# A router product with its operands exchanged, and the first routing pick moved ahead of the last group's norm

## The edit

The product takes the turned tokens as the stationary operand (128x128) and the router weights as the moving one (8 columns), 16 matmuls a group in place of 4; the logits come out with tokens on partitions. The copy by ScalarE and the four transposes back are gone. A product waits tile by tile for its copy rather than for all four. `pick(0)` and `locate(0)` move ahead of the last group's norm; `pick` copies the raw logits, and the scaling by 1 / rms moves into `below_top`.

```diff
@@ tensor: router
-                pe.wait_ge(turned_out, SOME * (g + 1))
-                at_least(pe, logit_t_out, g - 1)
-                for c in range(KC):
-                    mm = pe.matmul(logits_t[g % 2][0:E, :], rw[:, c, :], xnt[g % 2][:, c, :], start=(c == 0), stop=(c == KC - 1))
-                mm.then_inc(logit_t_full, 1)
-
-            def turn_logits(g):
-                pe.wait_ge(logit_t_out, g + 1)
                 at_least(pe, chosen_done, g - 1)
                 for t in range(SOME):
-                    tr = pe.transpose(logits[g % 2][:, t * E:(t + 1) * E], logit_t[g % 2][0:E, t * P:(t + 1) * P], ident[0:E, 0:E])
-                tr.then_inc(logit_full, 1)
+                    pe.wait_ge(turned_out, SOME * g + t + 1)
+                    for c in range(KC):
+                        mm = pe.matmul(logits[g % 2][:, t * E:(t + 1) * E], xnt[g % 2][:, c, t * P:(t + 1) * P], rw[:, c, :],
+                                       start=(c == 0), stop=(c == KC - 1))
+                mm.then_inc(logit_full, 1)
@@ scalar: logits_out(g) and its four calls are deleted
@@ vector: pick
                 dve.wait_ge(logit_full, g + 1)
-                dve.tensor_tensor(logit[:, some, :], raw, inv_rms[:, some, None].broadcast_to([P, SOME, E]), ALU.mult)
+                if g == 0:
+                    dve.wait_ge(con_in, 16)
+                    dve.wait_ge(zeroed, 3)
+                dve.tensor_copy(logit[:, some, :], raw)
@@ vector: below_top
+                dve.wait_ge(rms_done, 1)
+                dve.tensor_tensor(logit[:, some, :], logit[:, some, :], inv_rms[:, some, None].broadcast_to([P, n, E]), ALU.mult)
@@ vector: the order at the start
             dve.tensor_scalar(var[:, FIRST:NT], mv[:, FIRST:NT, 1], LN_EPS, None, ALU.add).then_inc(var_done, 1)
+            pick(0)
             dve.wait_ge(rstd_done, 1)
...
             dve.tensor_scalar(mean_sq[:, :], mean_sq[:, :], RMS_EPS, None, ALU.add).then_inc(rms_in, 1)
+            locate(0)
             for t in range(FIRST, NT):
                 dve.tensor_scalar(normed_tile(t), x_sb[:, t, :], mv[:, t, 0:1], rstd[:, t:t + 1],
                                   ALU.subtract, ALU.mult).then_inc(normed, 1)
-            dve.wait_ge(con_in, 16)
-            dve.wait_ge(zeroed, 3)
-            dve.wait_ge(rms_done, 1)
-            pick(0)
-            locate(0)
             gate_up_low(0, 0, range(CH_GU // 2))
```

More of the change, by code:

```diff
@@ L1106, in mixture_of_experts @@
         hots = ew[:, 1, NP2:NP2 + KC].rearrange("p n k d -> p (n k) d")
-        logit_t = (poly, inner)
         turn = psum("turn", [P, 2, KC, P])
@@ L1112, in mixture_of_experts @@
         logits = (logits_even, down)
-        logits_t = (gate, up)
         ranks = psum("ranks", [P, 2, SOME, E])
@@ L1118, in mixture_of_experts @@
         rw_done, turned, turned_out = sem("rw_done"), sem("turned"), sem("turned_out")
-        logit_t_full, logit_t_out, logit_full = sem("logit_t_full"), sem("logit_t_out"), sem("logit_full")
+        logit_full = sem("logit_full")
         stat, var_done, rstd_done, xn_out = sem("stat"), sem("var_done"), sem("rstd_done"), sem("xn_out")
@@ L1224, in _ @@
             load_gate_up(1, 0, range(CH_GU // 2))
-            sp.wait_ge(logit_t_full, NG - 1)
+            sp.wait_ge(logit_full, NG - 1)
             load_down(0)
@@ L1345, in _ @@
             router(0)
-            turn_logits(0)
             turn_tokens(1)
@@ L1349, in _ @@
             router(1)
-            turn_logits(1)
             turn_tokens(2)
@@ L1353, in _ @@
             router(2)
-            turn_logits(2)
             turn_tokens(3)
@@ L1358, in _ @@
             router(3)
-            turn_logits(3)
             invert(1)
@@ L1435, in tokens_out @@
                     if t % SOME == 0:
-                        at_least(act, logit_t_full, g - 1)
+                        at_least(act, logit_full, g - 1)
                     at = t % SOME * P
                     act.activation(xnt[g % 2][:, :, at:at + P], turn[:, t % 2, :, :], ACT.Copy).then_inc(turned_out, 1)
[L1440 to L1443, removed]
             def exponent(some, n):
@@ L1464, in _ @@
             tokens_out(0)
-            logits_out(0)
             tokens_out(1)
             round_gate_up(0, 0, range(CH_GU // 2))
-            logits_out(1)
             tokens_out(2)
             round_gate_up(0, 0, range(CH_GU // 2, CH_GU))
-            logits_out(2)
             exponent(EARLY, 1)
             tokens_out(3)
-            logits_out(3)
             exponent(LATE, 2)
```

## The program it belongs to

```python
x = x + _L0_xattn_ref(_layernorm(x), ctx_512, ...)
x = x + _L0_attn_ref(_layernorm(x), ...)
x = x + _L0_ffn_ref(_layernorm(x), ...)
# in _L0_ffn_ref, with 2048 tokens, F = 512, E = 8 experts, k = 2:
var = jnp.mean(jnp.square(x), axis=-1, keepdims=True)
router_input = x * rsqrt(var + 1e-06) * rsqrt(F) * router_scale
logits = jnp.einsum('gsd,de->gse', router_input, router_logits)
probs = softmax(logits)
_, choices = jax.lax.approx_max_k(logits, k=2)
# the tokens are sorted by expert; each expert's gated MLP runs on its rows;
# the two results of a token are weighted by its renormalized probs and added
```

## Baseline

| | |
|---|---|
| median of 3 runs | 1116.95 us (1116.1 to 1116.99) |
| profiled execution | 1117.42 us, span 1115.7 us |
| TensorE matmul busy | 1037.7 us, 93% of the span |
| VectorE busy | 639.3 us, 57% |
| ScalarE busy | 311.1 us, 28% |
| router stage | about 708 to 756 us of the span |
| 740 to 745 us, TensorE and VectorE busy | 2.12 us, 4.31 us |

### Profiler output for the unedited kernel

How to read it: one execution, slowest core, us unless ns; L and a number is a source line. 1 busy time by engine, 2 the same in 40 slices (tenths; PEclk the granted TensorE clock), 3 DMA queues, 4 the chain that set the end, 5 groups by cost and what they waited for, 6 DMA issues and landing times. The chain is left out here.

```text
span 1115.7 us, 24687 instructions
## 1 busy us (share of the span) xinstructions
PE 1037.7 (93%) x9672; PEld 843.5 (76%) x9673; DVE 639.3 (57%) x1163; ACT 311.1 (28%) x522; POOL 138.1 (12%) x172
## 2 busy tenths in 40 slices
PE   5879999899999999999999998866999999999993
PEld 4768888788887888878888887535878778778882
DVE  4677887664553556444555564786464666465551
ACT  4233344121121112121211111223343445255331
POOL 0000000000000000000000000201333333333431
PEclk9889999999999999999999998986999999999998
DMA  7000030001100110001100110744453664563432
GB/s 258 11 6 8 5 100 2 3 1 58 38 2 2 57 39 1 2 3 56 39 1 1 39 38 2 253 157 137 97 163 60 167 168 89 134 165 57 95 57 38
DMA packets 45122, 72.72 MB, mean 65 GB/s; under 512 B 6400, under 2 KB 14720, under 8 KB 45056
## 3 DMA queue, kind: packets, MB, share of 16 engines
q1 hardware_dynamic: 28544, 43.53, 11.6%
q0 software_dynamic: 7920, 18.76, 8.8%
q10 hardware_dynamic: 8592, 9.44, 2.7%
HBM read 53.56 MB, written 18.16 MB: 64 GB/s over the span
## 5 line engine op out<-in xcount | busy, mean ns | idle before, releaser
L739 PE MATMUL proj<-xt_hi,sa_wq_hi 128*128 128x512 f32 x256 | 101.7, 397 | 0.0
L740 PE MATMUL proj<-xt_lo,sa_wq_hi 128*128 128x512 f32 x256 | 99.8, 390 | 0.1
L741 PE MATMUL proj<-xt_hi,sa_wq_lo 128*128 128x512 f32 x256 | 99.7, 389 | 0.0
L739 PE MATMUL proj<-sa_wo_hi,sa_ot_hi 128*128 128x512 f32 x240 | 97.6, 407 | 0.0
L740 PE MATMUL proj<-sa_wo_lo,sa_ot_hi 128*128 128x512 f32 x240 | 94.3, 393 | 0.0
L741 PE MATMUL proj<-sa_wo_hi,sa_ot_lo 128*128 128x512 f32 x240 | 94.3, 393 | 0.0
L917 DVE TENSOR_TENSOR sa_qt<-proj,consts 128x512 f32<-128x512 f32 x64 | 44.1, 689 | 84.4 <-PE proj L741 84.4
L925 DVE TENSOR_TENSOR x<-proj,x 128x512 f32<-128x512 f32 x64 | 43.6, 682 | 67.5 <-PE proj L741 67.5
L1732 DVE TENSOR_TENSOR moe_at_lo<-moe_turn,moe_at_hi 128x512 fp32r<-128x512 f32 x35 | 24.1, 688 | 83.8 <-ACT moe_at_hi L1487 83.8
L735 POOL TENSOR_TENSOR rstd<-var,rsqrt_power 128x4 f32<-128x4 f32 x3 | 3.4, 1117 | 473.9 <-DVE var L966 473.9
L1381 PE MATMUL moe_gate<-moe_ew,moe_xgt_hi 128*128 128x512 f32 x140 | 57.0, 407 | 3.9 <-DVE moe_half_gelu L1713 2.2
(11 more groups left out here) (247 smaller groups left out, 2371.3 us busy)
## 6 DMA issues: line engine op xcount, KB each, us to landing
moe_gu_raw<-experts_dram SPq DMA_DIRECT2D x32, 512.0 KB, 4.1
moe_dn_raw<-experts_dram SPq DMA_DIRECT2D x16, 512.0 KB, 6.1
out_dram<-x SPq DMA_DIRECT2D x4, 1024.0 KB, 4.3
x<-x_dram SPq DMA_DIRECT2D x1, 3584.0 KB, 14.6
raw<-aq_dram ACTq DMA_DIRECT2D x3, 1024.0 KB, 5.1
raw<-ao_dram ACTq DMA_DIRECT2D x3, 1024.0 KB, 5.2
xn_dram<-x SPq DMA_DIRECT2D x3, 1024.0 KB, 12.5
raw<-xq_dram ACTq DMA_DIRECT2D x4, 256.0 KB, 6.0
```

The lines of the kernel that those rows point to most:

```text
L739: pe.matmul(out, lhs_hi, rhs_hi, start=first, stop=False)
L740: pe.matmul(out, lhs_hi, rhs_lo, start=False, stop=False)
L741: return pe.matmul(out, lhs_lo, rhs_hi, start=False, stop=last)
```

## On the chip

New time over old: 1.0068, so slower.

The changed kernel took 1123.67 us (median; 1123.02 to 1124.63) against 1116.96 us for the kernel before: ratio 1.0068, 95% interval 1.0053 to 1.0083, about 6.7 us slower. The forecast was 1115.4 us.

What follows compares the result with a forecast made beforehand. The prediction took TensorE and ScalarE to bound the router stage until the first pick, VectorE from then on. Terms 1.0 + 0.7 - 0.2 gave 1.5 us gained from 1116.96 us: 1115.4 us, range 1113.8 to 1117.2 us.

Steps and rivals of the forecast that it cites:

- one pace for all four products: Router products on TensorE: 16 products at 0.22 us for two records each, at most 3.5 us in a group.
- the estimate of 2.9 us: Router product on TensorE: estimated length in a group, below the 3.5 us bound, since fewer columns move.
- Waits that were to go: VectorE's later waits of 0.46 and 0.23 us for logits and counts were to vanish, a gain of 0.7 us.
- The earlier first pick: VectorE's first pick, with no copy and no turning back, could start near 713.9 us instead of 716.73.
- The first placing: VectorE's first placing near 716.7 us instead of 719.39, still held by the second group's turning: 2.7 us gained.
- the last group's norm, 1.91 us: VectorE work that formerly filled a wait, now behind the first placing on the path: 1.91 us of cost.
- 1.0 us of gain: About 1.0 us left from the earlier first placing after the norm's cost and a vanished wait of about 0.2 us.
- The way to the other side that was named: Router products: unhidden weight loads, 0.19 us a record, 6.1 us a group, time about 1118.5 us; no separate chance given.
- Placement of the loss: After the router stage: slot table, first gather and expert loop were to move up by the stage's 1.5 us gain.

## Looking back

### Why the prediction was wrong

**The main cause.** The router takes the tokens in four groups. For each group TensorE turns the tiles and multiplies them with the router weights (the product, now 16 matmuls, 32 records in the trace), VectorE picks two experts a token, TensorE counts them, and VectorE computes the places. The new product moves 8 columns against each 128-column weight load, and behind such products TensorE's granted clock fell from 1.00 to 0.50 (2.4 to 1.2 GHz). In the kernel before, whose products moved 512 columns, it stayed at 1.00 until the fourth group was picked. At half the clock a product took 6.82 us where the first one, at full clock, took 3.49; turns, counts and the products for the table of rows slowed with it; and VectorE, which the stage had been waiting for, came to wait for TensorE: 1.40, 2.56 and 2.26 us for logits and counts in the third and fourth groups, 6.2 us in place of 0.7. With the moving operand widened from 8 to 128 columns, and the order and number of products and weight loads kept, the kernel took 1.0003 of the time before (0.9991 to 1.0015), while the changed kernel took 1.0068 (1.0053 to 1.0083) and, measured again, 1.0052 (1.0033 to 1.0071). So the narrow operand is worth the difference of these ratios, 0.5 to 0.65%, 5 to 7 us, and the traces of both kernels show the clock as the way: with 128 columns it fell once before the fourth pick, in a pause, and came back within the next product.

The Trainium skill, on the page "TensorE: Matmul & The Clock Gate", section "What's actually happening", tells of two states of that clock, full and half, with activity releasing the throttle; this trace agrees on the levels, 1.00 and 0.50. The same section's table names idleness as what brings the half state; here the clock also fell in a stretch of 3.80 us that matmul records, with ends as the profile models them, filled without a gap, and the measurement decides.

**The step that failed: one pace for all four products.** The prediction took 0.22 us for the two records of a matmul from the count products of the kernel before, a row at full clock, and gave every group's product at most 3.5 us. For the first group that bound is right (3.49 us; the estimate of 2.9 us was too low, as the pace of 0.109 us a record did not shrink with the columns). For the later groups it fails: 3.72, 5.95 and 6.82 us. The full clock of that row was taken over without a reason that it would stay, and it did not: it changed with the products that were exchanged.

**Waits that were to go.** VectorE's short waits of 0.46 and 0.23 us in the third group were to vanish, 0.7 us of gain. They grew to 1.40 and 2.56 us, for the reason above. With 128 columns moving and the new order the second was gone, but the first was still 1.48 us: TensorE had stood idle for 2.75 us waiting for the second pick, and its clock fell in that pause. So part of this term would have failed with the wide product too.

**The earlier first pick: right in direction, lost one step later.** It was to start 2.8 us earlier and started 2.36 us earlier, measured from the stage's begin. The first placing was to gain 2.7 us and gained 1.12: it needs the counts, these stand behind the second group's turning, and that took 3.14 us instead of 2.51, and the counts 0.3 us more, at a mean clock of 0.58. With the last group's norm, 1.91 us, now on the path, as forecast, the second pick came 0.56 us later where 1.0 us of gain was forecast.

**The new order by itself.** With the old product kept and only the order changed, the kernel took 1.0015 (1.0004 to 1.0026): 1.7 us slower, since the first pick then waited 4.82 us for its logits and the norm followed behind it. With the new product kept and only the order put back it took 1.0050 (1.0030 to 1.0070). So the order is not what made most of the loss.

**The way to the other side that was named** gave each product about 6.1 us, 0.19 us a record, through weight loads that nothing hides, and 1118.5 us. That two later products came near this length (5.95 and 6.82 us) was luck, as the reason did not come true: at full clock the first product's loads and matmuls ran at 0.109 us a record. The time was 5.2 us worse than that case; the turns, the counts and the products for the table of rows, which the case left as they were, had slowed too.

**Placement of the loss.** That gains or losses of the stage pass to the end was right: 6.44 us when the table of rows was written, 6.9 us at the end of the span.

### What to carry to other kernels

Before exchanging the operands of a small product, look at what the old form did for TensorE's clock: a long moving operand that seems wasteful may be what keeps the neighbouring transposes and counts at full speed. Take a duration from a row only together with the granted clock of that row, and ask whether the change leaves that clock standing. If a product is paced by its weight loads, moving more columns costs little (3.57 us with 128 columns against 3.49 with 8 here) and is a cheap trial.

### What the runs showed of the hardware that was not expected

- A stretch that the profile shows as fully busy does not have a full clock for that: 3.80 of 3.80 us busy at a mean granted clock of 0.58, behind a product of 8 columns.
- With 128 weight columns loaded each time, a product of 32 records took 3.49 us with 8 columns moving and 3.57 us with 128, at full clock: the columns do not set its pace there.
- The clock also fell with pauses: in one of 2.75 us with 128 columns and the new order, and about 0.6 us after one of 1.05 us with 128 columns and the old order. A pause alone did not always do it: in the kernel before, one of 1.85 us just ahead of the stage left the clock at 1.00.
- With the narrow product executions scattered more: ten went from 1117.53 to 1126.77 us with it and the old order, ten from 1118.0 to 1120.63 us with the old product and the new order, which kept its clock, and 25 of the kernel before from 1115.36 to 1120.8 us. That the low clock makes the scatter is not shown.
